# The residual of five closing stages: a product with the identity on TensorE, or an addition on VectorE

## What was changed

In the five calls `light=True` is dropped, and nothing else changes. The stages then take the other branch of `close_layer`, in which VectorE's `tensor_tensor` adds the product into `X`.

```diff
-            close_layer(nc, core, "c0", X, XT, identf, eps, dense(YT, W["w0o"], BIAS["bo"]), light=True,
+            close_layer(nc, core, "c0", X, XT, identf, eps, dense(YT, W["w0o"], BIAS["bo"]),
                         arrives=(x_loaded, 16), turning=(Y, YT, 4))
...
-                close_layer(nc, core, "c2", X, XT, identf, eps, product, light=True, sent=(sent, 48),
+                close_layer(nc, core, "c2", X, XT, identf, eps, product, sent=(sent, 48),
                             weights=[tuple(w[n][:, k, :] for w in (w1h, w1, r1)) for n in w1h for k in range(KC)])
...
-            close_layer(nc, core, "c4", X, XT, identf, eps, product, light=True)
+            close_layer(nc, core, "c4", X, XT, identf, eps, product)
...
-            close_layer(nc, core, "c5", X, XT, identf, eps, dense(YT, W["wp"]), light=True,
+            close_layer(nc, core, "c5", X, XT, identf, eps, dense(YT, W["wp"]),
                         turning=(Y, YT, 4))
...
-                close_layer(nc, core, "c6", X, XT, identf, eps, dense(YT, W["w3o"]), light=True,
+                close_layer(nc, core, "c6", X, XT, identf, eps, dense(YT, W["w3o"]),
                             turning=(Y, YT, 2), sent=(sent3, 32), weights=up_weights("shared", 0, half))
```

## What the kernel has to compute

```python
x = L0_attn_x
x = _layernorm(x + _L0_attn_ref(x, ...))   # attention with capped scores
x = _layernorm(x + _L0_ffn_ref(x, ...))
x = _layernorm(x + _L1_attn_ref(x, ...))   # convolution and scan
x = _layernorm(x + _L1_ffn_ref(x, ...))
x = _layernorm(x + _L2_attn_ref(x, ...))   # retention in chunks of 32
x = _layernorm(x + _L2_ffn_ref(x, ...))    # causal attention
x = _layernorm(x + _L3_attn_ref(x, ...))   # causal attention, shared keys
x = _layernorm(x + _L3_ffn_ref(x, ...))    # experts
```

## Where the time went without the edit

| | |
|---|---|
| time, median of three runs | 4529.94 us (4529.11 to 4534.9) |
| the profiled execution's span | 4538.5 us |
| TensorE busy, matmuls | 3749.4 us (83%) |
| VectorE busy | 2555.9 us (56%) |
| ScalarE busy | 1939.8 us (43%) |
| identity products of the residual (256 columns) | 320, median 382 ns each |
| statistics of a tile in PSUM | 160, median 432 ns |
| statistics of a tile in SBUF (the stages without `light`) | 96, median 427 ns |
| normalisation of a tile from PSUM, from SBUF | 556 ns, 592 ns |

### Profiler output for the unedited kernel

The page is one execution under the profiler, slowest core; times in us unless marked ns, Lnnn a source line. Parts: engine busy times, 40 slices in busy tenths (PEclk is TensorE's granted clock), DMA queues, the critical chain, the costliest instruction groups (busy, mean ns, idle before and its releaser), DMA issues. The chain is left out here.

```text
span 4538.5 us, 83442 instructions
## 1 busy us (share of the span) xinstructions
PE 3749.4 (83%) x32226; PEld 2699.7 (59%) x32226; DVE 2555.9 (56%) x5767; ACT 1939.8 (43%) x2880; POOL 1013.9 (22%) x1464
## 2 busy tenths in 40 slices
PE   2779897999577979799957887969995789796998
PEld 1557555677455756467745575647774557564676
DVE  6354585656436458565643645855663365585565
ACT  1952355331394226442149432634215842363411
POOL 2301122124220212103432021210343202121043
PEclk8988898899697889899969798979997979897998
DMA  2000000010000000001000000000100000000010
GB/s 77 1 29 1 6 2 21 1 46 1 29 1 29 5 1 2 21 1 46 10 20 1 28 5 1 2 21 2 46 10 20 1 28 5 1 1 21 3 44 19
DMA packets 12618, 69.08 MB, mean 15 GB/s; under 512 B 3174, under 2 KB 4584, under 8 KB 7912
## 3 DMA queue, kind: packets, MB, share of 16 engines
q1 hardware_dynamic: 12264, 64.30, 3.7%
HBM read 60.10 MB, written 4.19 MB: 14 GB/s over the span
## 5 line engine op out<-in xcount | busy, mean ns | idle before, releaser
L698 DVE TENSOR_REDUCE a_MX<-a_S 128x1 f32<-128x512 f32 (+3 forms) x1152 | 603.4, 553 | 147.9 <-PE a_S L519 86.4
L642 ACT ACTIVATE a_P<-a_S 128x1024 f32<-128x1024 f32 (+1 forms) x480 | 448.7, 937 | 445.8 <-PE a_O L553 215.1
L553 PE MATMUL a_O<-a_P,a_Vh 128*32 128x128 f32 (+1 forms) x11520 | 522.8, 281 | 138.1 <-ACT a_P L642 137.7
L489 PE MATMUL a_S<-a_QT,a_KT 99*128 99x128 bf16 (+11 forms) x3328 | 611.2, 284 | 4.0 <-DVE a_QT L685 3.5
L553 PEld LDWEIGHTS a_O<-a_P,a_Vh 128*32 128x32 f32 (+1 forms) x11520 | 348.7, 115 | 237.7 <-ACT a_P L642 173.9
L515 PE MATMUL a_S<-a_KT,a_QT 96*128 96x512 bf16 (+3 forms) x1152 | 408.1, 365 | 39.4 <-DVE a_MX L698 22.0
L1827 POOL TENSOR_TENSOR f3hl<-h_g,f3hh 128x512 fp32r<-128x512 f32 (+2 forms) x176 | 235.9, 1341 | 703.7 <-DVE f3hh L98 703.7
L489 PEld LDWEIGHTS a_S<-a_QT,a_KT 99*128 99x128 bf16 (+2 forms) x3328 | 281.0, 99 | 148.1 <-issue 62.7
L1809 ACT ACTIVATE h_g<-h_pg 128x512 f32<-128x512 f32 (+2 forms) x176 | 104.8, 596 | 605.4 <-PE h_pg L1774 312.0
L631 ACT ACTIVATE a_T<-a_S 128x1536 f32<-128x1536 f32 x192 | 278.4, 1451 | 61.4 <-PE a_S L489 40.0
L971 ACT ACTIVATE c_rs<-c_mv,eps 128x1 f32<-128x1 f32 x256 | 75.3, 294 | 501.6 <-DVE c_mv L931 498.4
(11 more groups left out here) (374 smaller groups left out, 8917.7 us busy)
## 6 DMA issues: line engine op xcount, KB each, us to landing
s_w_raw<-in_w SPq DMA_DIRECT2D x4, 2944.0 KB, 10.5
s_wdn_raw<-in_wdn SPq DMA_DIRECT2D x4, 2048.0 KB, 15.0
s_sgu_raw<-in_sgu SPq DMA_DIRECT2D x4, 1408.0 KB, 5.9
XTl_raw<-in_xt SPq DMA_DIRECT2D x5, 1024.0 KB, 5.8
X<-in_x SPq DMA_DIRECT2D x4, 1024.0 KB, 5.8
s_w1g_raw<-in_w1g SPq DMA_DIRECT2D x4, 1024.0 KB, 5.0
s_w1u_raw<-in_w1u SPq DMA_DIRECT2D x4, 1024.0 KB, 7.7
s_w1d_raw<-in_w1d SPq DMA_DIRECT2D x4, 1024.0 KB, 9.8
```

The lines of the kernel that those rows point to most:

```text
L489: last = nc.tensor.matmul(dst, KT[0:r, u if kper else 0, j, kb * P:(kb + 1) * P], QT[0:r, u, j, qb * P:(qb + w) * P], start=first, stop=en ...
L553: last = nc.tensor.matmul(O[gr * GW:(gr + 1) * GW, sl * P:(sl + 1) * P], v, p, start=(s == 0 and r == 0), stop=True, skip_group_check=True)
L642: nc.scalar.activation(Pb[(u * NS + s) % NPB][:, 0:w], src[:, 0:w], ACT.Exp, scale=50.0 if cap else scale).then_inc(exp_done, 1)
L698: nc.vector.tensor_reduce(MX[:, qb, (a // 4):(a // 4) + 1], S1[(u * NC + ci) % 2][:, 0:(e - a) * P], AX.X, ALU.max).then_inc(mx_taken, 1)
```

## Expected

Waits grow at every stage's end, so only TensorE-bound stages can gain. Terms 4.2 + 2.2 + 0.2 - 0.9 - 0.8 = 4.9 us per batch, near 20 over four, shaded to 16: 4514 us, range 4499 to 4532.

## Measured

Run time stayed within half a per cent, up by 0.25%.

The changed kernel takes 4544.8 us (median of nine runs, 4536.85 to 4549.2), against 4531.08 us for the kernel before on the same occasions (nine runs, 4527.73 to 4539.47). The ratio is 1.0025, with a 95% interval of 1.0015 to 1.0035: slower by about 11 us, where 16 us faster were forecast. (The two medians lie 13.7 us apart. Here and in the experiments a gain or loss is read from the ratio with its interval, which is not exactly the quotient of the two medians.)

The account below looks back on a forecast made before the run.

Parts of the forecast that it names:

- After the scan mixer: Closing stage after the scan mixer, at clock 0.50: dropping the identity product, 0.99 us of a 3.59 us tile, gains 4.2 us per batch.
- After the second attention: Closing stage after the second attention: comes out 0.2 us ahead per batch.
- After the third: Closing stage after the third attention, with weight cuts on VectorE: 0.8 us behind per batch.
- After the first attention: Closing stage after the first attention: the longer normalisation chain takes back half; with the slow first tile, 2.2 us gained.
- After retention: Closing stage after retention: VectorE becomes the limit at 1.68 us per tile against 1.58, about 0.9 us lost.
- the strongest way to a slower time: Idle TensorE granted clock 0.50 after retention and into the next projection: some 8 us per batch, 4542 us; slower given 0.09.

## Looking back

### Why the prediction was wrong

**The main cause.** The kernel became slower by 0.25% because TensorE, relieved of the identity product in the closing stage after retention, stood idle for more than half of that stage and was granted the low clock (half speed) at its end and in the first 4.2 us of the projection that follows. With only that stage changed the whole kernel took 1.0025 times its time before, as much as with all five changed (1.0025). With TensorE's waits in that stage filled by products that nothing reads, it took 0.9999 times the time before with one stage changed, and 0.9990 times with all five. The projection, whose code is the same in all these kernels, took 22.1 us before, 24.0 with the change and 22.1 with the waits filled. Between the forecast and the measured time lie 27 us. Filling the waits brought about 16 of them back, 7.7 by the traces in the projection and the others in places not explained; a further 10 are a gain after the scan mixer of 7 us in place of some 17, told below.

The Trainium skill, "TensorE: Matmul & The Clock Gate", Part 1, says that a gate sets TensorE's clock by how busy it has recently been. In the stage after retention the trace agrees: the clock stayed at 1.00 with TensorE busy for 10.14 of 15.76 us (before) and for 12.30 of 16.94 (waits filled), and fell with 7.61 of 16.35. It also fell, 0.9 us before the stage's end, with 10.63 of 17.83, where the identity product was kept as unread work on the chain. Busy time alone does not settle it: in the trace before, the stage after the scan mixer ran at 0.50 throughout with TensorE busy for 29.26 of 33.05 us, and no run here says why.

**The stages themselves were forecast well.** The forecast summed what the five stages gain and lose, 4.9 us per batch, 20 in all; measured in the two traces it is 18.6. After the scan mixer 4.2 us per batch were forecast and 4.16 measured. After the second attention a gain of 0.2 was forecast and 0.21 measured in three of four batches. After the third a loss of 0.8 was forecast and 0.94 measured. After the first attention 2.2 us were forecast and 1.4 measured on average, but there the stage took from 19.76 us (low clock for 0.6 us of it) to 24.89 (for 14.7 us), against 23.61 to 23.84 before. That its average came near the forecast is chance.

**After retention the size was near and the reason wrong.** A loss of 0.9 us was forecast, because VectorE would become the limit at 1.68 us per tile. The loss was 0.58 us, and the time of a tile did not change. VectorE did become busy without a gap in the last three tiles, but at 1.58 us from one addition to the next, because it started the addition 0.33 us after a subtraction whose duration is given as 0.42. Busy durations were summed where starts had to be subtracted. What did grow is the end of the stage: from the last tile's first VectorE operation to the next block 4.61 us (1636.24 to 1640.85) in place of 3.87 (1642.58 to 1646.45). Of these 0.74 us, 0.47 lie ahead of the last transposes, where the addition of 0.45 us is on the chain, and 0.27 behind their start, where the clock was low. The rows before (start and duration in us, then engine, line and operation):

```profile
1642.58 0.43 DVE L930 BATCH_NORM_STATS2 c_st<-c_ps 128x6 f32<-128x256 f32 x1 [0.76 <-PE c_ps L884]
...
1644.34 0.89 PE L850 MATMUL c_tp<-s_identf,X 128*128 128x128 f32 x4 [1.54 <-ACT X L949]
1646.45 0.47 PE L159 MATMUL p_ps<-h_wa,XTh 128*128 128x512 f32 x1 [1.22 <-PEq L840]
```

and after:

```profile
1636.24 0.41 DVE L923 TENSOR_TENSOR X<-X,c_ps 128x256 f32<-128x256 f32 x1
...
1638.47 1.18 PE L850 MATMUL c_tp<-s_identf,X 128*128 128x128 f32 x4 [1.15 <-ACT X L949]
1640.85 0.77 PE L159 MATMUL p_ps<-h_wa,XTh 128*128 128x512 f32 x1 [1.20 <-PEq L840]
```

**The step that failed is that the sum ended with the stages.** It put the stretches behind them at nothing, although their code runs at the clock that the stage leaves behind. They lost 23.9 us in the traces, more than the stages gained. The projection behind retention alone lost 7.7. The forecast did name this mechanism as the strongest way to a slower time, with 4542 us, and the measured 4544.8 is close to it, but by luck: it gave 8 us per batch to the one place, where 2.5 were measured (0.58 in the stage, 1.92 in the projection), and it left the gain after the scan mixer whole. The chance that it gave to a slower time was 0.09. The profile before had shown what it needed for more: stages that begin after an idle TensorE ran at 0.50 in their first microseconds (the experts of the second batch at 0.81 over their first 8 us), and the change takes work off TensorE in five places.

**The gain after the scan mixer is real only while the clock there is low.** In the profiled execution before, that stage ran at 0.50 in all four batches, 33.06 us each, and the forecast counted the whole of the difference to 28.9. With that stage alone changed the kernel gained only 7 us (ratio 0.9985, from 0.9973 to 0.9997), not 16.6. In the four traced kernels that left this stage as it was and changed others, the clock rose inside it in 8 of 16 batches, and it then took 29.3 or 26.4 us with the identity product still in it. The row of this stage in one such batch, of the kernel with one stage changed and the waits there filled; it gives the stretch, its length, the busy time (and the instructions) of TensorE's matmuls, its weight loads, VectorE, ScalarE and GpSimd, then the granted clock, here 0.76:

```profile
1459.72:1486.15 26.43, 21.66 (x81) 13.02 (x81) 17.22 (x49) 9.70 (x26) 0.00 (x0) 0.76 0.00 0
```

and the same stage in the profiled execution before:

```profile
1461.43:1494.48 33.05, 29.26 (x80) 17.95 (x81) 17.50 (x49) 9.82 (x26) 0.00 (x0) 0.50 0.00 0
```

Without the identity product it took 28.9 us in all twelve traced batches. That suggests that the product also worked for the clock there; that the average gain is smaller than one trace made it is what the time shows. How often the clock rose there in the timed runs before is not known. But the traced execution had a mean granted clock of 0.888, as low as the lowest of the 53 runs of the kernel before that stood beside the experiments (0.888 to 0.897), and in these a low clock goes with a long time: 4539.35 us at 0.888, 4519.21 at 0.896.

**What stays open.** The experts and the last stage lost 10.5 us in the traces. They began with over 5 us at the low clock in all twelve batches of the three traced kernels in which the stage ahead of them was changed, and in four of the twenty batches of the five in which it was not, so the change there seems to make it likelier; but no run fills the waits in that stage, and three of the four came in the kernel with only the stage after the scan mixer changed. The fourth was the first batch before, which is part of why the two profiled executions differ by less than the medians. The projection and attention behind the second attention's stage lost 5.1 us, and the feed-forward block and retention behind the scan mixer's 4.5; no run takes these apart either. Nor does one show why the stage after the scan mixer stays at the low clock while TensorE is busy.

### What to carry to other kernels

Work taken off TensorE can also be taken from what keeps its clock up, as it was after retention. Before moving an operation off an engine whose clock follows its work, read the granted clock at the end of the stage and ask what the block behind it would cost at half speed: here the low clock cost the projection 1.9 us, more than the stage's own loss of 0.6. And where an engine must wait, cheap work placed in the wait can be worth more than the time it takes: unread products that made the stage after retention 0.59 us longer brought 1.9 us back behind it. The 0.59 us were the last of these products, which ran on after the last tile was ready; whether fewer would do is not shown.

### What the runs showed of the hardware that was not expected

- The same unchanged stage takes very different times by the clock it meets: after the scan mixer 33.06, 29.3 or 26.4 us, after the first attention 19.76 to 24.89 (within the trace of the changed kernel), after the second 20.09 or 21.67, the experts up to the last stage 189.3 or 191.1. These differences are as large as those that the change makes, and which of them the later stages met differed between kernels that differ in one earlier stage.
- Putting back TensorE's old amount of work does not bring its clock back when the stage grows with it: 10.63 us busy in 17.83 lost the clock, 10.14 in 15.76 did not.
- By the profile's rows two VectorE operations on different tiles overlapped: an addition started 0.33 us after a subtraction whose duration is given as 0.42.
